# Recommendation tower on one core: a looped program with split operands against an unrolled one with rounds of 512 samples

**Profile.** The page is one execution under the profiler, slowest core; times in us unless marked ns, Lnnn a source line. Parts: engine busy times, 40 slices in busy tenths (PEclk is TensorE's granted clock), DMA queues, the critical chain, the costliest instruction groups (busy, mean ns, idle before and its releaser), DMA issues.

```text
span 584.0 us, 8412 instructions
## 1 busy us (share of the span) xinstructions
PE 457.4 (78%) x3016; PEld 403.0 (69%) x3016; DVE 225.7 (39%) x296; ACT 264.9 (45%) x632; POOL 308.8 (53%) x327
## 2 busy tenths in 40 slices
PE   6737885578988978698777989869996787859967
PEld 4626874477876868477765878658894687649856
DVE  3347652234253526052441454324342542513321
ACT  2137252542537453452625444274523735266662
POOL 5447656566565666666565646645364564620000
PEclk8858888788796998969897699858899998988978
DMA  5551111111111111111111111111111111100000
GB/s 125 178 151 37 46 43 45 51 40 51 42 49 42 51 45 46 50 44 47 45 45 45 46 44 38 48 40 40 33 46 45 37 46 33 43 26 1 1 0 0
DMA packets 17709, 27.52 MB, mean 47 GB/s; under 512 B 8635, under 2 KB 11203, under 8 KB 17680
## 3 DMA queue, kind: packets, MB, share of 16 engines
q0 software_dynamic: 10240, 20.99, 13.8%
q1 hardware_dynamic: 7424, 6.11, 3.6%
q10 hardware_dynamic: 16, 0.01, 0.0%
HBM read 27.08 MB, written 0.01 MB: 46 GB/s over the span
## 4 chain that ended last, share of the span: by engine, by line
PE 45%; another core or an unknown queue 15%; issue 14%; ACT 14%; SPq 6%; DVE 4%; DMA 1%; ACTq 0%; DVEq 0%
PE gram L402 15%; PE ring L440 10%; PE ring L358 10%; ACT xt L572 6%; PE ring L387 4%; ACT pairs_or_h L593 3%; DVE onehot L692 3%; PE ring L416 2%; SPq L273 2%; ACT xt L561 2%; DMA b<-in_b_top 1%; ACT A L579 1%; PE idb L347 1%; PE ring L429 1%
## 5 line engine op out<-in xcount | busy, mean ns | idle before, releaser
L306 POOL DMA_INDIRECT rows<-in_tbl,ids_all x320 | 308.0, 962 | 206.9 <-DMA rows<-in_tbl,ids_all 86.5
L402 PE MATMUL gram<-xt 128*128 128x104 f32 x1024 | 141.2, 293 | 11.1 <-issue 6.8
L402 PEld LDWEIGHTS gram<-xt 128*128 128x128 f32 x1024 | 134.3, 210 | 15.4 <-issue 10.9
L358 PE MATMUL ring<-onehot,table_hi 125*128 125x256 f32 x368 | 110.9, 329 | 19.3 <-ACT xt L561 10.3
L692 DVE TENSOR_TENSOR onehot<-idb,vrow 125x2048 fp32r<-125x2048 f32 x48 | 110.0, 2291 | 20.6 <-PE idb L347 13.2
L772 DVE COPY A<-gram 32x208 f32<-32x208 f32 x64 | 32.5, 508 | 203.8 <-remote 101.8
L358 PE MATMUL ring<-onehot,table_lo 125*128 125x256 f32 x368 | 102.3, 306 | 1.3 <-issue 1.2
L358 PEld LDWEIGHTS ring<-onehot,table_hi 125*128 125x128 f32 x368 | 78.4, 213 | 29.8 <-issue 12.2
L440 PE MATMUL ring<-x_or_h_split,w_hi 128*128 128x256 f32 (+1 forms) x384 | 86.7, 307 | 7.7 <-issue 2.9
L578 ACT COPY A<-gram 32x208 f32<-32x208 f32 x64 | 32.8, 513 | 127.5 <-remote 85.3
L387 PE MATMUL ring<-ident,rows 128*128 128x128 f32 x320 | 55.7, 324 | 40.6 <-ACT xt L561 22.1
(11 more groups left out here) (48 smaller groups left out, 225.2 us busy)
## 6 DMA issues: line engine op xcount, KB each, us to landing
rows<-in_tbl,ids_all POOLq DMA_INDIRECT x320
xt<-in_tbl SPq DMA_DIRECT2D x6, 500.0 KB
dense<-in_r_dense_features SPq DMA_DIRECT2D x16, 64.0 KB
A<-in_W_top SPq DMA_DIRECT2D x2, 256.0 KB
xt<-in_W_top SPq DMA_DIRECT2D x2, 256.0 KB
pairs_or_h<-in_W_top SPq DMA_DIRECT2D x1, 512.0 KB
ids_all<-in_ids SPq DMA_DIRECT2D x1, 208.0 KB, 3.3
xt<-in_W_top SPq DMA_DIRECT2D x1, 190.0 KB
```

What stands on the lines that cost most here:

```text
L306: pool.indirect_dma_start(rows[:, t % 2, g, :], None, aps[f"tbl_{f}"], bass.IndirectOffsetOnAxis(ap=ids_all[:, 4 * r + t + 2, f:f + 1].bit ...
L358: last = pe.matmul(ps[:, 0:HALF], part[:, m, k, :], onehot[:, buf, k, :], start=(k == 0 and part is table_hi), stop=(k == KT - 1 and part ...
L402: last = pe.matmul(gram[:, s % 2, g // PER_BANK, col:col + QUAD * NA], four, cols, start=True, stop=True)
```

**Starting point.**

| | before |
|---|---|
| median of 3 runs | 587.72 us (586.75 to 587.74) |
| profiled execution, its own time | 585.86 us |
| its span in the profile | 584.0 us |
| mean granted TensorE clock | 0.865 |
| TensorE busy | 457.4 us (78%) |
| VectorE busy | 225.7 us (39%) |
| ScalarE busy | 264.9 us (45%) |
| GpSimd busy | 308.8 us (53%) |

**Computes.**

```python
e = jnp.stack([tbl_0[ids[:, 0]], ..., tbl_25[ids[:, 25]]], axis=1)
combined = jnp.concatenate([dense_features[:, None, :], e], axis=1)       # 2048 x 27 x 128
interactions = jnp.einsum('bfd,bgd->bfg', combined, combined)[:, TRIU_I, TRIU_J]   # 351 pairs
z = jnp.concatenate([dense_features, interactions], axis=1)
h = jnp.concatenate([z, r_dense_features], axis=1)                        # 2048 x 607
h = jnp.maximum(h @ W_top1 + b_top1, 0.0)                                 # 512
h = jnp.maximum(h @ W_top2 + b_top2, 0.0)                                 # 256
y = h @ W_top3
```

**Modification.** The program is unrolled, with no loop on any engine. A round is 512 samples in one XT, and its lookups write 512 columns each. Eight tables are looked up instead of six, so 18 are gathered; the rows lie in a ring of 45 places. The onehot of a table is built in two chunks of four blocks (the same 2,048 values each as one onehot before), in one buffer. The ids come in transposed by a DMA from the host's layout, 512 at a time, and are spread over a whole PSUM bank. Layers 1 and 2 are plain fp32 with no splits on VectorE. The order of stages is written out.

```diff
-LOOKUP_TABLES = [2, 5, 10, 12, 13, 14]
+LOOKUP_TABLES = [2, 5, 10, 12, 13, 14, 15, 19]
+ROWS = 45
-        onehot = sb("onehot", [VP, 2, KT, HALF], F32R)
-        rows = sb("rows", [P, 2, NG, D])
-        XT = [sb(f"xt{h}", [D, HALF, QW]) for h in range(2)]
+        onehot = sb("onehot", [VP, CH, KC, RS], F32R)
+        rows = sb("rows", [P, ROWS, D])
+        XT = sb("xt", [D, RS, QW])
-        idb = ctx.enter_context(nc.psum_tensor("idb", [P, HALF], F32))
+        idb = ctx.enter_context(nc.psum_tensor("idb", [P, RS], F32))
...
+        for r in range(NB):
+            A, B = 2 * r - 2, 2 * r - 1
+            yield "lookup", r, 0, 0
+            if r:
+                yield from layer("layer2", A, 0, 1)
+            yield "lookup", r, 1, 0
+            if r:
+                yield from layer("layer3", A, 0)
+                yield from layer("unblock", B, *range(NU))
+            yield "lookup", r, 2, 0
+            yield "lookup", r, 3, 0
+            if r:
+                yield from layer("pairs", B, *range(len(K_PAIR)))
+            yield "lookup", r, 4, 0
+            if r:
+                yield from layer("layer1", B, 0, 1)
+            yield "lookup", r, 5, 0
+            if r:
+                yield from layer("layer1", B, 2, 3)
+            yield from rows(r, 0, *every)
+            yield "lookup", r, 6, 0
+            if r:
+                yield from layer("layer2", B, 0, 1)
+            yield "lookup", r, 7, 0
+            if r:
+                yield from layer("layer3", B, 0)
+            yield from rows(r, 1, 0)
+            for s in range(TSTEPS):
+                yield "products", r, 0, s
+                if s < 3:
+                    yield from rows(r, 1, s + 1)
+            yield from rows(r, 1, 4)
+            for s in range(TSTEPS):
+                yield "products", r, 1, s
+                yield from rows(r, 2, s)
+            yield from rows(r, 2, 4)
+            A, B = 2 * r, 2 * r + 1
+            yield from layer("unblock", A, *range(NU))
+            if r < NB - 1:
+                for s in range(TSTEPS):
+                    yield "products", r, 2, s
+                    if s == 2:
+                        yield from layer("pairs", A, *range(len(K_PAIR)))
+                    yield from rows(r, 3, s)
+                yield from rows(r, 3, 4)
+                for s in range(TSTEPS):
+                    yield "products", r, 3, s
+                    yield from layer("layer1", A, s)
...
+            def lookup(r, m):
+                ps = claim("lookup", r, m, 0)
+                u = r * NL + m
+                if r == 0:
+                    pe.wait_ge(lo_ready, m + 1)
+                for c in range(CH):
+                    pe.wait_ge(onehot_ready, CH * u + c + 1)
+                    for k in range(KC):
+                        for part in (table_hi, table_lo):
+                            last = pe.matmul(ps, part[:, m, c * KC + k, :], onehot[:, c, k, :],
+                                             start=(c == 0 and k == 0 and part is table_hi),
+                                             stop=(c == CH - 1 and k == KC - 1 and part is table_lo))
+                        if c == CH - 1 and k == 0 and m + 1 < NL:
+                            spread_ids(r, m + 1)
+                    last.then_inc(first_chunk_used if c == 0 else ring_filled, 1)
...
-                terms = [(k, rows, wp, xp) for k, rows in blocks for wp, xp in ((0, 0), (1, 0), (0, 1))]
...
+                ps = claim("layer1", r, h, n)[:, 0:HALF]
+                pe.matmul(ps.rearrange("p (j i) -> p j i", j=QUAD), w1[:, 0, n * P:(n + 1) * P], dense_of(h),
+                          start=True, stop=False)
+                for k, (k0, w) in enumerate(K_PAIR):
+                    last = pe.matmul(ps, w1[0:w, 1 + k, n * P:(n + 1) * P], x[0:w, k, :], start=False, stop=(k == KX - 1))
+                last.then_inc(ring_filled, 1)
```

More of the change, by code:

```diff
@@ L100, in stages @@
[L100 to L136, removed]
@@ new lines, in build, with stages, rows, layer @@
+    assert (NL, NX, TSTEPS, H1 // P, H2 // P) == (8, 5, 4, 4, 2)
+    def stages():
+        def rows(r, t, *groups):
+            for g in groups:
+                yield "rows", r, t, g
+        def layer(stage, H, *blocks):
+            for n in blocks:
+                yield stage, H // 2, H % 2, n
+        every = range(NX)
+        for r in range(NB):
[46 more added lines that the diff above has]
+                    yield from layer("layer1", A, s)
+            else:
+                for s in range(TSTEPS):
+                    yield "products", r, 2, s
+                    if s == 2:
+                        yield from layer("pairs", A, *range(len(K_PAIR)))
+                yield from layer("layer1", A, *range(H1 // P))
+                yield from layer("layer2", A, 0, 1)
+                yield from layer("layer3", A, 0)
+                yield from rows(r, 3, *every)
+                for s in range(TSTEPS):
+                    yield "products", r, 3, s
+                yield from layer("unblock", B, *range(NU))
+                yield from layer("pairs", B, *range(len(K_PAIR)))
+                yield from layer("layer1", B, *range(H1 // P))
+                yield from layer("layer2", B, 0, 1)
+                yield from layer("layer3", B, 0)
@@ L160, in build, with filled @@
+    RING_STAGES = ("rows", "lookup", "unblock", "pairs", "layer1", "layer2", "layer3")
+    USE = {}
+    for stage in stages():
+        if stage[0] in RING_STAGES:
+            USE[stage] = len(USE)
+    def filled(*stage):
+        return USE[stage] + 1
     with ExitStack() as ctx:
@@ L206, in build @@
-        w2_raw = pairs_or_h1[:, 0:H1 // P * H2].rearrange("p (k n) -> p k n", n=H2)
+        early_a = A[:].rearrange("p a g -> p (a g)")
+        y_row = pairs[0:1].rearrange("p j x -> p (j x)")[:, 0:HALF]
+        W = KT * D
+        h1_flat, w1_flat, w2_flat = (t[:].rearrange("p k s -> p (k s)") for t in (h1, w1, w2))
+        assert ROWS - 2 * NG >= KT
+        late_rows = rows[:, 2 * NG:2 * NG + KT, :].rearrange("p k d -> p (k d)")
+        raw_places = [h1_flat[:, 0:W], early_a[:, 0:W], w1_flat[:, 0:W], w1_flat[:, W:2 * W], w2_flat[:, 0:W], late_rows]
@@ L296, in _, with gathers @@
+            sp.dma_start(w2[:], W2.rearrange("(k p) n -> p k n", p=P)).then_inc(weights_landed, 16)
+            for k in range(2, NTILE):
+                load_dense(k)
+                if k % T == 2 and 1 < k // T + 1 < NB:
+                    load_ids_round(k // T + 1)
         @block.gpsimd
         def _(pool):
-            def gathers(r, t):
-                k = 4 * r + t + 2
+            def gathers(k):
                 for g, f in enumerate(GATHER_TABLES):
-                    if g in BREAKS and k * NG + g > 0:
-                        last = k if g else k - 1
-                        pool.wait_ge(rows_landed[last % 2], 16 * (last // 2 * NG + (g or NG)))
-                    pool.indirect_dma_start(
-                        rows[:, t % 2, g, :], None, aps[f"tbl_{f}"],
-                        bass.IndirectOffsetOnAxis(ap=ids_all[:, 4 * r + t + 2, f:f + 1].bitcast(U32), axis=0),
-                    ).then_inc(rows_landed[t % 2], 16)
@@ L311, in gathers_after @@
-            def gathers_after(r, t):
-                pool.wait_ge(filled_rows, USES_X * (4 * r + t + 1))
-                gathers(r, t)
+                    i = k * NG + g
+                    if i >= ROWS and (g == 0 or group_of(i - ROWS) != group_of(i - ROWS - 1) or i == ROWS):
+                        pool.wait_ge(ring_filled, filled("rows", *group_of(i - ROWS)))
+                    if i == 2 * NG:
+                        pool.wait_ge(lo_ready, NRAW)
+                    pool.indirect_dma_start(
+                        rows[:, i % ROWS, :], None, aps[f"tbl_{f}"],
+                        bass.IndirectOffsetOnAxis(ap=ids_all[:, k, f:f + 1].bitcast(U32), axis=0),
+                    ).then_inc(rows_landed[k % 3], 16)
@@ L321, in _ @@
             pool.wait_ge(ids_landed, 16)
-            gathers(-1, 2)
-            gathers(-1, 3)
-            for r in range(NROUND):
-                for t in range(4):
-                    gathers_after(r, t)
-            gathers_after(NROUND, 0)
-            gathers_after(NROUND, 1)
+            for k in range(NTILE):
+                gathers(k)
         @block.tensor
         def _(pe):
-            use = [0]
-            def claim(start):
-                n = use[0]
-                use[0] += 1
-                if not isinstance(start, int) or start + n >= RING:
-                    pe.wait_ge(emptied, start + n - RING + 1)
-                return ring[:, bank_of(start, n), :]
@@ L343, in spread_ids @@
-            def spread_ids(m, col):
-                f = LOOKUP_TABLES[m]
-                pe.matmul(idb[:, 0:HALF], ident_r[0:NTAB, f:f + 1].to_broadcast([NTAB, P]),
-                          ids_t[:, col], start=True, stop=True).then_inc(idb_ready, 1)
-            def lookup(start, buf, m, ready, col):
```

(233 more changed lines are left out.)

478 lines of the change are left out of this document (138 added, 340 removed).

**Outcome.** New time over old: 1.1644, so slower.

The changed kernel takes 685.26 us (678.55 to 690.89, 10 runs) against 587.72 us in the same series: a ratio of 1.1644, 95% interval 1.1593 to 1.1694. It is about 97 us slower, far outside the predicted range of 556 to 626 us. (The ratio leaves out runs over 1.5% above the fastest of their kernel; the medians do not.)

A forecast was written before the change was run, and what follows sets the result against it. The prediction took TensorE to bound the kernel in its steady part. It summed 588 us + 33 us of added work - 27 us of idle time = 594 us, and forecast 593 us, between 556 and 626 us.

The forecast's parts named there:

- TensorE bounds the kernel in its steady part.: Steady part: TensorE is busy 91 to 101 of each 120 us, the rest mostly waiting for ScalarE to empty ring banks.
- GpSimd has fewer gathers and stays off the path.: Gathers on GpSimd: two fewer per tile, so GpSimd was claimed not to limit the time; no term in the sum.
- Idle time falls by 27 us, since rows go between products.: TensorE's 127 us standing still: loop jumps, waits for VectorE's splits and transpose bursts go, saving 27 us.
- Work: 457 to 490 us busy.: TensorE's lookups and fp32 layers, less dropped transposes: 28 us more at full clock, 33 us at 0.865.
- The first round, "about 8 times 6.8 us": Lookups of the first round: eight tables, each two onehot chunks plus about 2.2 us; the start gets no shorter.
- The way to the other side.: TensorE's steadier stream lifts the clock from 0.865 to 0.93, idle falls to 105 us: 559 us; chance of faster 0.42.

**Why the prediction was wrong.**

**The main cause.** GpSimd's indirect gathers hold up TensorE while they run, and the change made them cost more. With all but the first 45 gathers left out the changed kernel took 549.9 us, and with every gather running but read by nobody 683.7 us; missing rows are not the reason. The larger part of the loss is the order. The row ring holds 45 rows and is emptied only behind the sixth lookup of a round, so GpSimd stands still during the lookups (194 us in all, against 35 us before), and then issues its indirect DMAs beside the products, whose short hand-overs they delay. Giving the ring back during the lookups, with the same gathers and matmuls, brought the time to 622.3 us. That is 61 of the 107 us by which the kernel whose rows nobody reads (683.7 us; the changed kernel itself took 685.3 us in another series) is above the kernel before on that chip (576.7 us).

The other 46 us lie, by the traces, ahead of the first products, which start at 97 us instead of 53.5 us. Where plain DMAs of SyncE stood in for the gathers they started at 62 us, so most of this goes with the gathers too. The change had taken out GpSimd's waits for its own landings: before, at most seven gathers ran without a pause, and after, the first 36 did, beside the first lookups. That this is the reason was not tried.

The forecast of 593 us leaned to slower for the added work alone; the price of the gathers was not in its sum.

**"TensorE bounds the kernel in its steady part."** This step failed first. TensorE was busy about 80% before, but the time was not set by its work. GpSimd's stream of gathers ran almost without a stop (478 of 515 us on its own business, some 30 us for a tile), and TensorE had time to spare: with the later gathers left out the kernel before took 488.6 us instead of 576.7 on the same chip, and with its layers in plain fp32, which the prediction priced at 21 us more, it took 0.9749 of its time. How much of the 88 us is GpSimd's pace and how much its hold on TensorE is open. The waits that the prediction put down to ScalarE were in part waits for late signals: ScalarE itself stood idle for 85 us, in 25 waits of the kernel before, for products whose records had ended well before:

```profile
ACT A L578 <- remote: 85.3, 25, 6.7
```

**"GpSimd has fewer gathers and stays off the path."** This is the step that cost the most. Their number fell by 32, their busy time from 309 to 276 us, and their price rose from 88 to 134 us (each kernel against itself without the later gathers), or from 0.31 to 0.55 us for each gather left out. The prediction looked at GpSimd's busy share, and neither at when the ring lets it run, nor at what TensorE does meanwhile, nor at the waits that had broken its stream into sevens.

**"Idle time falls by 27 us, since rows go between products."** It rose from 127 to 180 us. Without the later gathers it was 84 us in the changed kernel and 64 us in the kernel before, so the new arrangement saved no idle time there either. From its first to its last products a round took 83 us, and 56 us without gathers.

**Work: 457 to 490 us busy.** Measured 501 us. The added work was priced at 28 us at full clock. With the later gathers left out of both kernels, at clocks of 0.926 and 0.922, TensorE was busy 423.2 us in the kernel before and 463.8 us in the changed one, 41 us more. One form was missed: layer 1 reads the dense features in place, 128 or 512 bytes apart, and 64 such records take 0.42 us each, against 0.22 us for one that reads contiguously. Timeline of the changed kernel:

```profile
343.92 1.03 PE L422 MATMUL ring<-xt,w 128*128 128x256 f32 x2
344.77 1.48 PE L425 MATMUL ring<-x,w 128*128 128x256 f32 x6
345.90 0.59 PE L356 MATMUL ring<-onehot,table_hi 125*128 125x512 f32 x1
```

Two records of L422 span 0.85 us from start to start, and the six of L425 start 0.22 us apart. The 0.235 us that the prediction took for a plain fp32 record is a stretch's length over its 14 records, the whole of the last one included; they start 0.22 us apart as well. The records of the changed kernel were busy 501 us with its gathers and 464 us without the later ones; its mean clock was 0.827 instead of the 0.865 that the prediction took, and 0.922 once the gathers were gone.

Without the later gathers on either side the changed kernel is 61 us slower; 39 of these lie ahead of the first products, and its rounds take 123 us instead of 105. How this divides among eight tables, fp32 layers and order was not tried.

**The first round, "about 8 times 6.8 us".** The prediction took from this that the start gets no shorter, and gave it no term in its sum; it grew by 44 us. Eight times 6.8 us, from the first lookup at 12 us, puts the first products near 66 us; they came at 62 us with SyncE's plain DMAs, where a table took just under 6 us. So the chain was priced a little high for a kernel without gathers, and far too low beside them.

**The way to the other side.** The clock of 0.93 and 105 us of idle time, for 559 us, is close to what the changed kernel does with its later gathers left out (0.922, 84 us, 549.9 us). The prediction expected it from a steadier stream with the gathers in place. What kept it away was the gathers.

**What to carry to other kernels.**

Before pricing a change on the busiest engine, add up for each slower engine its busy time, its gaps between issues and its waits on its own transfers: a stream that hardly ever waits for others may set the pace, at whatever busy share; leave it out and see. A buffer ring that is given back in only one part of a round turns a steady stream into bursts, so ask in which stage the ring empties and what runs beside the burst. A wait that looks like mere caution, as GpSimd's for its own landings, may keep the bursts short, so price its removal. Where a consumer starts long after its producer's recorded end and nothing else is named, compare stretches with and without each background stream.

**What the runs showed of the hardware.**

GpSimd's indirect gathers of 128 rows (0.95 us each, one every 1.25 us) delay what TensorE completes: in one stretch by 6.9 and 10.1 us between a modelled end and its semaphore. Leaving 243 of them out took 134 of 683.7 us from one kernel; leaving 280 out took 88 of 576.7 us from the other, the pace of GpSimd included. The same bytes by SyncE's plain DMA cost nothing that shows (rounds of 123 us either way, though on two chips). In the changed kernel 49 of the 70 updates of TensorE that came over 1 us late fell into pauses between gathers; with plain DMAs none came so late. In which step of a gather the hold lies was not tried. The Trainium skill, SBUF — State Buffer, section "SBUF: two separate sides", states that a DMA and a compute operation cannot slow one another; for SyncE's plain DMAs these runs agree, and for GpSimd's indirect ones they do not, and here the measurement decides. That the two meet in SBUF is not shown.

The kernel before took 576.7 us on one chip and 618.6 us on another, while the changed kernel with plain DMAs took 523.4 us on the slower of the two. So it may be the price of the gathers that differs from chip to chip; no kernel without them ran on both.
